# Attention with an output projection spread over the steps: each projection part moved ahead of the second scores

### Which function is being tuned?

```python
x = x + attn(layernorm(x))
x = x + ffn(layernorm(x))
# attn: q 16 heads of 16, k 4 heads of 16, v 4 heads of 64, rotary q and k
scores = jnp.einsum('bkgqd,bkld->bkgql', qg, k) / D_K ** 0.5
probs = jax.nn.softmax(scores, axis=-1)
ctx = jnp.einsum('bkgql,bkle->bkgqe', probs, v)     # 1024 columns per token
return ctx @ W_out + b_out
```

### What does the change do?

The projection part of a step is issued between the first scores and the second scores, at steps 0, 2, 4 and 6. Each part waits only for the block's context that it reads. The four tiles behind the last step get a bank each, and are done part by part over all four tiles.

```diff
+        bank_last = (7, 4, 5, 2)
...
-            at_ln, at_neg, at_proj, at_add = 1, 2, (1, 2, 4, 6), 7
+            at_ln, at_neg, at_proj, at_add = 1, 2, (0, 2, 4, 6), 7
...
-                def project(pb, part):
+                def project(bank, pb, part):
 
                     quad, pairs, tile = projection(pb)
-                    if part == 0:
-                        pe.wait_ge(b_ctx, QUAD * (quad + 1))
-                        if pb > QUAD:
-
-                            pe.wait_ge(b_added, pb - QUAD)
-                    mm = nc.tensor.matmul(ps[:, bank_misc, 0:D],
+                    pe.wait_ge(b_ctx, QUAD * quad + part + 1)
+                    if bank == bank_misc and part == 0 and pb > QUAD:
+
+                        pe.wait_ge(b_added, pb - QUAD)
+                    mm = nc.tensor.matmul(ps[:, bank, 0:D],
...
                     if n + LEAD < UNITS:
                         scores_max(n + LEAD)
+                    if kt in at_proj and pb >= QUAD:
+                        project(bank_misc, pb, at_proj.index(kt))
                     if n < last_step:
                         scores(n + 1)
-                    if kt in at_proj and pb >= QUAD:
-                        project(pb, at_proj.index(kt))
                     context(n)
...
-                for pb in range(BLOCKS, BLOCKS + QUAD):
-                    for part in range(QUAD):
-                        project(pb, part)
+
+                pe.wait_ge(b_exp2, UNITS)
+                for part in range(QUAD):
+                    for pb in range(BLOCKS, BLOCKS + QUAD):
+                        project(bank_last[pb - BLOCKS], pb, part)
```

More of the change, by code:

```diff
@@ L814, in keep_context, with add_output @@
                     nc.vector.tensor_copy(ctx_t[:, pb % (2 * QUAD), :], ps[:, bank_ctx, :]).then_inc(b_ctx, 1)
-                def add_output(pb):
+                def add_output(bank, pb):
                     quad, _, tile = projection(pb)
@@ L820, in add_output @@
                     dve.wait_ge(b_biased, tile // 2 + 1)
-                    nc.vector.tensor_tensor(xs[:, tile, :], xs[:, tile, :], ps[:, bank_misc, 0:D],
+                    nc.vector.tensor_tensor(xs[:, tile, :], xs[:, tile, :], ps[:, bank, 0:D],
                                             ALU.add).then_inc(b_added, 1)
@@ L834, in _ @@
                     if kt == at_add and pb >= QUAD:
-                        add_output(pb)
+                        add_output(bank_misc, pb)
                     if kt == TPB - 1:
@@ L849, in _ @@
                 for pb in range(BLOCKS, BLOCKS + QUAD):
-                    add_output(pb)
+                    add_output(bank_last[pb - BLOCKS], pb)
         with nc.Block() as block:
```

### What did one profiled run look like?

How to read it: one execution, slowest core, us unless ns; L and a number is a source line. 1 busy time by engine, 2 the same in 40 slices (tenths; PEclk the granted TensorE clock), 3 DMA queues, 4 the chain that set the end, 5 groups by cost and what they waited for, 6 DMA issues and landing times. The chain is left out here.

```text
span 1298.5 us, 17431 instructions
## 1 busy us (share of the span) xinstructions
PE 1213.4 (93%) x5312; PEld 462.1 (36%) x5312; DVE 881.8 (68%) x1477; ACT 1119.5 (86%) x1809; POOL 121.9 (9%) x167
## 2 busy tenths in 40 slices
PE   6886799999999999999999999999999999999887
PEld 4553223333333333333333333333333333333554
DVE  5877666666666666666666666666666666662686
ACT  3444899999999999999999999999999999995121
POOL 6888100000000000000000000000000000000010
PEclk9997699999999999999999999999999999999999
DMA  4657211111111111111111111111111111100011
GB/s 143 190 174 226 60 38 45 43 41 44 44 46 46 45 47 47 47 46 47 47 47 46 47 46 47 47 47 47 47 47 47 47 47 47 35 2 2 24 48 57
DMA packets 64691, 74.31 MB, mean 57 GB/s; under 512 B 25714, under 2 KB 39779, under 8 KB 64611
## 3 DMA queue, kind: packets, MB, share of 16 engines
q1 hardware_dynamic: 64050, 72.54, 20.0%
q10 hardware_dynamic: 560, 0.79, 0.2%
HBM read 53.36 MB, written 19.92 MB: 56 GB/s over the span
## 5 line engine op out<-in xcount | busy, mean ns | idle before, releaser
L790 DVE TENSOR_REDUCE negm<-ps 128x1 f32<-128x1024 f32 x512 | 625.9, 1223 | 328.2 <-PE ps L674 328.2
L751 ACT ACTIVATE ps<-ps,negm 128x1024 f32<-128x1024 f32 x512 | 568.5, 1110 | 10.8 <-DVE negm L790 10.8
L703 PE MATMUL ps<-probs,vg 128*64 128x512 f32 x2048 | 553.9, 619 | 21.5 <-DVE ctx_t L814 11.5
L765 ACT ACTIVATE probs<-ps 128x1024 f32<-128x1024 f32 x512 | 534.6, 1044 | 15.4 <-PE ps L688 13.3
L674 PE MATMUL ps<-k,q 48*128 48x512 f32 x1024 | 261.6, 508 | 16.5 <-ACT ps L751 14.2
L674 PEld LDWEIGHTS ps<-k,q 48*128 48x128 f32 x1024 | 97.2, 187 | 428.2 <-issue 294.7
L688 PE MATMUL ps<-q,k 50*128 50x512 f32 x1024 | 217.1, 420 | 3.3 <-ACT probs L765 0.7
L715 PE MATMUL ps<-wo,ctx_t 128*128 128x256 f32 x512 | 175.7, 428 | 2.6 <-DVE xs L821 1.8
L703 PEld LDWEIGHTS ps<-probs,vg 128*64 128x64 f32 x2048 | 103.2, 135 | 193.2 <-issue 192.8
L571 POOL TENSOR_TENSOR rstd<-var_eps,neg_half 128x2 f32<-128x2 f32 x16 | 11.4, 712 | 1125.3 <-DVE var_eps L556 1125.3
L751 ACT ACTIVATION_READ_ACCUMULATOR ps<-ps,negm 128x1 f32 x512 | 115.0, 225 | 0.0
(11 more groups left out here) (61 smaller groups left out, 490.6 us busy)
## 6 DMA issues: line engine op xcount, KB each, us to landing
q<-qk_parts SPq DMA_DIRECT2D x384, 64.0 KB, 2.6
qk_parts<-parts_t SPq DMA_DIRECT2D x16, 512.0 KB, 4.0
k<-qk_parts SPq DMA_DIRECT2D x64, 128.0 KB
vg<-v_rows SPq DMA_DIRECT2D x32, 256.0 KB, 8.1
xs<-in_L_attn_x_dram SPq DMA_DIRECT2D x8, 512.0 KB, 5.5
v_rows<-v_out SPq DMA_DIRECT2D x8, 512.0 KB, 5.2
k<-qk_parts SPq DMA_DIRECT2D x64, 64.0 KB
q<-shift_rows SPq DMA_DIRECT2D x256, 2.0 KB
```

What stands on the lines that cost most here:

```text
L703: mm = nc.tensor.matmul(ps[h * DV:(h + 1) * DV, bank_ctx, :], vg[pb // 2 % KRING][:, kt, :], probs[:, n % RING, h, :], start=(kt == 0), st ...
L751: nc.scalar.activation(tile, tile, ACT.Exp, bias=negm[:, pb % 4, col], accum_out=den[:, pb % 4, col]).then_inc(b_exp1, 1)
L765: nc.scalar.activation(probs[:, n % RING, :, :], ps[:, bank_s2:bank_s2 + 2, :], ACT.Exp).then_inc(b_exp2, 1)
L790: nc.vector.tensor_reduce(negm[:, pb % 4, j % TPB:j % TPB + 1], ps[:, bank:bank + 2, :], AX.XY, ALU.max, negate=True).then_inc(b_max, 1)
```

### How fast was the old version?

| what | value |
|---|---|
| time, median of 3 runs | 1300.25 us (1297.45 to 1301.17) |
| the profiled execution's own time | 1300.3 us |
| its span | 1298.5 us |
| TensorE matmul busy | 1213.4 us (93%) |
| ScalarE busy | 1119.5 us (86%) |
| VectorE busy | 881.8 us (68%) |
| GpSimd busy | 121.9 us (9%) |

### Faster or slower?

The kernel now needs 1.1% more time.

The changed kernel took 1314.03 us (median of 4 runs, 1312.87 to 1315.66) against 1300.24 us: ratio 1.0111, interval 1.009 to 1.0131. It is 13.8 us slower, 1.1%.

A forecast was written before the change was run, and what follows sets the result against it. ScalarE, about 16.1 us per block, was taken as the limit, with TensorE at 15.9 keeping up on average. Gains of 18 us in the loop and some 2 us behind the last step gave 1281 us, range 1269 to 1297.

The forecast's parts named there:

- the cost of the new order on TensorE: Attention loop: no work removed; TensorE steps counted at 2.31 us with a projection part and 1.67 us without.
- 15.9 us of TensorE with 16.1 of ScalarE per block: Attention block of eight steps: TensorE keeps up on average, but falls 0.3 us behind at each projection step.
- ScalarE held by late first scores: One place in the earlier trace: row maximum ended at 615.33, its exponential began at 615.36; at most 25 us to gain.
- less overlap between split scores: Projection steps, slower case: second scores late beyond slack, ScalarE waits 0.15 us more at 240 steps, 1318 us; chance 0.08.
- fill the wait for the context copy: Block's first step: a part at step 0 instead of 1 fills this wait and makes parts alternate strictly; no separate size.
- the gain of 18 + 2 us: Whole change: 0.3 us per block kept over 60 blocks, 18 us, and some 2 us behind the last step.
- Moving the first scores 0.63 us ahead of the second: Projection steps: first scores leave 0.63 us earlier against second scores, so the row maximum is no longer delayed.
- Some 2 us: Behind the last step: three 0.61 us waits for the addition go, together with the wait for the last copy.

### Why was the prediction wrong?

**The main cause.** The prediction forecast 1281 us from moving the projection part between the first and the second scores; the kernel took 1314.03 us. With the order of the calls put back alone, and the new steps and banks kept, it took 1281.83 us. The order costs 32 us, and it does so in TensorE's own time: a step with a part takes TensorE 2.50 us from first scores to first scores, and 2.31 us in the old order. The part between the two score pairs makes four changes between matmuls of different form in a step, where there were three. That is 0.19 us at 240 steps, 0.76 us per block of eight. Four steps of 2.50 and four of 1.68 us are 16.72 us; the block took 16.8, with 3.2 us of pauses on TensorE in a window of 870 us. With the order put back TensorE's sum is 15.9 us and the block took 16.2, since there ScalarE, without a pause between its exponentials, sets the pace. The difference of nearly 0.6 us in 60 blocks is 35 us, against 32 measured.

Against the kernel before, the changed one pays the 0.76 us per block and saves the wait for the context copy, which cost 0.45 us from start to start. That leaves 0.3 us, as 16.8 against 16.5 us per block show, or 19 us in 60 blocks. Less the 3.4 us won behind the last step, this is 16 us; 13.8 were measured.

**The step that failed.** The prediction put the cost of the new order on TensorE at nothing: it took the 2.31 and 1.67 us of a step with and without a part as unchanged by a mere reordering, and so its comparison of 15.9 us of TensorE with 16.1 of ScalarE per block. The runs show 2.50 us in place of 2.31, and 16.72 in place of 15.9 per block. The trace of before had the price in it. These lines of it show first scores, second scores and a part in the loop, then second scores and a part in one of the last steps, where no first scores are left:

```profile
608.94 0.50 PE L674 MATMUL ps<-k,q 48*128 48x512 f32 x2
...
609.28 0.40 PE L688 MATMUL ps<-q,k 50*128 50x512 f32 x2
...
609.61 0.70 PE L715 MATMUL ps<-wo,ctx_t 128*128 128x256 f32 x2
...
1179.21 0.51 PE L688 MATMUL ps<-q,k 50*128 50x512 f32 x2
...
1179.64 0.70 PE L715 MATMUL ps<-wo,ctx_t 128*128 128x256 f32 x2
```

Side by side, the pairs cost 0.34 and 0.33 us from start to start; alone, a pair cost 0.43. The change sets both pairs apart at each projection step. TensorE had less room for this than 15.9 against 16.1 us says: with the 0.45 us for the context copy its own time was 16.4 of the 16.5 us that a block took before.

The prediction also read one place of that trace as ScalarE held by late first scores (row maximum ended at 615.33, first exponential began at 615.36). That was only half of it:

```profile
613.89 0.40 PE L688 MATMUL ps<-q,k 50*128 50x512 f32 x2
...
614.10 0.22 ACT L751 ACTIVATION_READ_ACCUMULATOR ps<-ps,negm 128x1 f32 x1
...
614.34 1.02 ACT L765 ACTIVATE probs<-ps 128x1024 f32<-128x1024 f32 x1
```

The second exponential just before it had itself begun 0.15 us late (0.24 us behind the start of the accumulator read, elsewhere 0.09), as the second scores ended only at 614.29. It ran until 615.36, when the first one began. In that place ScalarE waited for both kinds of scores, and putting the part ahead of the second ones helps only the first.

**What a change of form costs.** The form of a matmul is how much of the array its weights take. A step goes through three forms: scores in half the rows, the part with all rows and columns, the context in half the columns. Three changes per projection step in the old order are four in the new one. Two comparisons put a number on a change. Old against new order gives 2.50 - 2.31 = 0.19 us. Splitting the part into two matmuls of 64 columns, the context's form, gave a step of 2.46 us in the new order (four changes; the kernel took 1303.47 us) and 2.11 us, summed from starts, in the old one (two changes; 1274.88 us): 0.17 us per change, if both cost the same. The traces also show what is lost. Between scores of one form the second weight load starts 0.16 us ahead of its matmul; behind the part it starts with it. With the part in the context's form, the context's weight load starts 0.21 us ahead, and behind a whole part with its matmul. So a change of form costs the head start of the next weight load, which is of the size of the 0.17 to 0.19 us; whether it is all of the price is not separated. The Trainium skill, in TensorEngine Tiling (Array Packing), section Key Properties, says that changing the tiling mode, not merely the tile, drains TensorE; the distances measured here agree with that, 0.17 to 0.19 us for a change.

**The way to the slower side.** The prediction named less overlap between split scores as the way to lose, at 1318 us, near what came. But it priced it as a wait of ScalarE for late second scores, 0.15 us at each part, and gave it little chance; that the figure is near the result is luck, as the time was TensorE's. With the part ahead of both scores at odd steps, so that the second scores still start behind it but three changes of form are paid, the kernel took 1297.60 us, 16 us less than the changed one. Lateness is not the main cause. That kernel's block took 16.5 us like the one before, with the same 0.2 us beyond TensorE's sum and the idle time at the context copy, so no cost of lateness shows in it.

**What was right.** Parts at steps 0, 2, 4 and 6 do fill the wait for the context copy: ahead of the context matmul, 19.4 us of idle time in the window from 300 to 1170 us became 0.0. In the old order these steps and the new banks bring 17 us (ratio 0.9866), most of the gain of 18 + 2 us (1280 us, by its own sum) that the prediction put down to the whole change. So the size of the gain was about right and its owner wrong: it came from the steps, while the new order only took away. Filling the wait is what brought it, as far as the runs show: parts at steps 1, 3, 5 and 7 alternate as strictly but leave the wait (18.0 us in 850), and that kernel, with the part ahead of both scores, took 1297.60 us against 1298.73 for the kernel before. Moving the first scores 0.63 us ahead of the second showed no gain of its own.

**The tail.** Some 2 us were expected from banks of their own for the last four tiles. From the last context matmul to the last addition it went from 11.0 to 7.6 us: 3.4 us, undersized but on the right side.

### What carries over to other kernels?

When TensorE is within a few per cent of the limit, the order of its matmuls is a cost of its own: keep matmuls of one form (half the rows, half the columns, the whole array) next to each other and count the changes of form per step before and after a reordering. Read the cost of a matmul from start to start in both neighbourhoods, not from its mean, and look whether the next weight load starts ahead of its matmul. Add the waits of an engine to its own sum before calling another one the limit. And time the parts of a bundled change apart: here the order lost about twice what the choice of steps and the new banks had won.

### What did the runs show of the hardware?

The same pair of score matmuls cost TensorE 0.33 us beside another pair of its form and 0.43 us between other forms. In the steps shown, where nothing held it, the weight load of a matmul started 0.16 to 0.21 us ahead of it behind a matmul of its form, and together with it behind one of another form. A matmul of 128 x 128 weights and 256 columns of data, given as two of 128 x 64, cost 0.48 us instead of 0.63 ahead of a matmul of that form, and 0.59 between two of another. The narrower form was no slower in either place. Where it saved a change of form it took 0.20 us off TensorE's step, but the kernel gained 7 us only, as ScalarE set the pace; between other forms it took off 0.04 us, and the kernel, paced by TensorE, gained 10.6 us.
